# Attention and a quantised FFN: turning the quantised rows over by DMA, with PSUM banks for the FFN and P's transpose in halves

**Profiler page.** How to read it: one execution, slowest core, us unless ns; L and a number is a source line. 1 busy time by engine, 2 the same in 40 slices (tenths; PEclk the granted TensorE clock), 3 DMA queues, 4 the chain that set the end, 5 groups by cost and what they waited for, 6 DMA issues and landing times.

```text
span 2637.0 us, 34207 instructions; the slowest of 8 cores (2628.1 to 2637.0 us)
## 1 busy us (share of the span) xinstructions
PE 2563.0 (97%) x12692; PEld 1178.4 (45%) x12692; DVE 1287.7 (49%) x2695; ACT 548.8 (21%) x657; POOL 67.4 (3%) x118
## 2 busy tenths in 40 slices
PE   6989999999999999999989999999999999999996
PEld 2444444444444444444434444444444444444442
DVE  1311335555555555555542122555555555555555
ACT  0022122222222222222212111222222222222221
POOL 3000000000000000000010000000000000000000
PEclk9989999999999999999989999999999999999998
DMA  9941132333333333332276102223323233333321
GB/s 162 150 136 64 64 73 64 72 77 72 73 72 75 82 82 82 73 72 73 71 159 127 48 33 69 68 73 74 75 72 72 72 78 82 84 78 73 72 68 56
DMA packets 321202, 212.49 MB, mean 81 GB/s; under 512 B 269200, under 2 KB 285584, under 8 KB 320528
## 3 DMA queue, kind: packets, MB, share of 16 engines
q1 hardware_dynamic: 285936, 147.39, 23.7%
q0 software_dynamic: 26656, 46.14, 9.6%
q10 hardware_dynamic: 8448, 16.78, 1.7%
HBM read 113.82 MB, written 54.53 MB: 64 GB/s over the span
## 4 chain that ended last, share of the span: by engine, by line
PE 95%; DMA 2%; DVE 2%; ACT 1%; issue 1%; POOL 0%; DVEq 0%; ACTq 0%; SPq 0%; POOLq 0%
PE psO L315 34%; PE psS L306 33%; PE psS L272 8%; PE psS L285 8%; PE psO L337 8%; PE ps L257 2%; PE psT L325 1%; DMA VP<-w 1%; DMA gts<-GT 1%; PE ps L292 0%; ACT Pb L701 0%; DVE x L499 0%; ACT GT L672 0%; DVE scor L445 0%; POOL VP L151 0%
## 5 line engine op out<-in xcount | busy, mean ns | idle before, releaser
L315 PE MATMUL psO<-VP,PT 128*128 128x512 bf16 x4096 | 899.1, 380 | 8.8 <-DVE x L499 8.8
L306 PE MATMUL psS<-XT,qtt 128*128 128x512 bf16 x4096 | 903.9, 379 | 2.4 <-DVE csb L439 1.2
L315 PEld LDWEIGHTS psO<-VP,PT 128*128 128x128 bf16 x4096 | 401.8, 98 | 495.9 <-issue 15.8
L306 PEld LDWEIGHTS psS<-XT,qtt 128*128 128x128 bf16 x4096 | 398.1, 98 | 472.1 <-issue 3.4
L445 DVE TENSOR_SCALAR_CACHE_REDUCE scor<-psS,csb 128x1024 f32<-128x1024 f32 x256 | 327.8, 1282 | 301.6 <-PE psS L306 290.2
L701 ACT ACTIVATE Pb<-scor,stats 128x4096 bf16<-128x4096 f32 x64 | 237.4, 3709 | 518.3 <-DVE stats L458 518.3
L532 DVE SCALAR_TENSOR_TENSOR attn<-psO,stats,r2b 128x512 f32<-128x512 f32 x128 | 96.2, 751 | 434.4 <-PE psO L315 434.4
L285 PE MATMUL psS<-XT,Mb 128*128 128x512 bf16 x1024 | 232.4, 388 | 13.0 <-ACT GT L672 12.5
L337 PE MATMUL psO<-wqT,aqT 128*128 128x512 fp8e4 x1024 | 233.0, 381 | 6.2 <-ACT aqT L709 6.2
L272 PE MATMUL psS<-W,XT 128*128 128x512 bf16 x1024 | 226.3, 382 | 3.2 <-DVE VP L427 3.1
L427 DVE TENSOR_TENSOR VP<-psS,b4b 128x512 bf16<-128x512 f32 x128 | 88.4, 692 | 247.5 <-PE psS L272 247.4
(11 more groups left out here) (76 smaller groups left out, 845.9 us busy)
## 6 DMA issues: line engine op xcount, KB each, us to landing
r2b<-xt SPq DMA_DIRECT2D x64, 512.0 KB, 4.3
out<-x SPq DMA_DIRECT2D x64, 512.0 KB, 4.3
XT<-xf POOLq DMA_DIRECT2D x16, 1024.0 KB, 47.6
gts<-GT ACTq DMA_DIRECT2D x16, 1024.0 KB, 4.3
qtt<-gts POOLq DMA_DIRECT2D x64, 256.0 KB, 3.0
x<-wt SPq DMA_DIRECT2D x16, 512.0 KB, 4.3
VP<-w3t POOLq DMA_DIRECT2D x8, 256.0 KB, 15.4
VP<-w POOLq DMA_DIRECT2D x8, 256.0 KB, 16.9
```

The costliest lines, as they stand in the source:

```text
L306: mm = e.matmul(psS[:, j % 4, :], qtt[:, i % 2, c, :], XT[:, c, j * TBW:(j + 1) * TBW], start=(c == 0), stop=(c == 7))
L315: mm = e.matmul(psO[:, h, :], PT[:, t, :], VP[:, t, h * TBW:(h + 1) * TBW], start=(t == 0), stop=(t == LAST), skip_group_check=True)
```

**Starting point.**

| | us |
|---|---|
| median of 3 runs | 2637.75 (2632.6 to 2704.13) |
| the profiled execution's own time | 2638.58 |
| its span, slowest core | 2637.0 (cores 2628.1 to 2637.0) |
| TensorE matmul busy | 2563.0 (97%) |
| VectorE busy | 1287.7 (49%) |
| ScalarE busy | 548.8 (21%) |
| share of TensorE in the chain that ended last | 95% |
| TensorE clock granted, share of full | 0.99 |

**Task.**

```python
def attn(x, W1, b1, W2, b2, W3, b3, W4, b4):
    Q, K, V = x @ W1 + b1, x @ W2 + b2, x @ W3 + b3
    scores = einsum('bse,bte->bst', Q, K) / sqrt(1024)
    return einsum('bst,bte->bse', softmax(scores), V) @ W4 + b4

def ffn(x, weight):
    w_scale = mean(abs(weight)) + 1e-8
    w_quant = clip(round(weight / w_scale), -1, 1)
    a_scale = max(abs(x), axis=-1, keepdims=True) + 1e-8
    a_quant = round(clip(x / a_scale * 127, -128, 127))
    return einsum('bsi,oi->bso', a_quant, w_quant) * (w_scale * a_scale / 127)

x = layernorm(x + attn(x, ...))        # x: [16, 4096, 1024] float32
x = layernorm(x + ffn(x, weight))
```

**Modification.** The eight TensorE transposes of the quantised rows (quant_t) and ScalarE's copy of them (quant_copy) are replaced by a transposing DMA from aqb to aqT, issued by SyncE ahead of P's. The banks of psT and psC become psF, and the FFN writes there instead of into psO. P's transposing DMA becomes two of 16 blocks each: the first may start when the PV product has finished the first half of the keys in its second pass, and PV waits for each half. The column sums for the scores move from bank 5 to columns 64 and up of bank 6. The identity matrix and its load go.

```diff
@@ PSUM
-            psT = p2.enter_context(nc.psum_tensor("psT", [128, GSZ, 128], BF16))
-            psC = p2.enter_context(nc.psum_tensor("psC", [128, TBW], F32))
+            psF = p2.enter_context(nc.psum_tensor("psF", [128, 2, TBW], F32))
             psO = p2.enter_context(nc.psum_tensor("psO", [128, 2, TBW], F32))
@@ sync_program
                 for i in range(NST + 3):
+                    if 2 <= i < NST + 2:
+                        g = til(b, i - 2)
+                        e.wait_ge(v_aq, g + 1)
+                        if g:
+                            e.wait_ge(mm_f, 2 * g)
+                        e.dma_start_transpose(out=aqT[:], in_=aqb[i % 2][:]).then_inc(xp_a, 16)
                     if i < NST:
                         g = til(b, i)
                         e.wait_ge(a_exp, g + 1)
-                        if g:
-                            e.wait_ge(mm_pv, 8 * g)
-                        e.dma_start_transpose(out=PT[:], in_=Pb[:]).then_inc(xp_p, 16)
+                        for p in range(2):
+                            if g:
+                                e.wait_ge(mm_pv, 8 * g - 2 + 2 * p)
+                            e.dma_start_transpose(out=PT[:, 16 * p:16 * p + 16, :],
+                                                  in_=Pb[:, 2048 * p:2048 * p + 2048]
+                                                  ).then_inc(xp_p[p], 16)
@@ tensor_program, gproj
+                if b and k == 0:
+                    e.wait_ge(v_at, 2 * til(b, 0))
...
-                        mm = e.matmul(ps8[:, 5, t:t + 1], XT[:, c, t * 128:(t + 1) * 128],
+                        mm = e.matmul(ps8[:, 6, 64 + t:65 + t], XT[:, c, t * 128:(t + 1) * 128],
@@ tensor_program, pv, quant_t, ffn
             def pv(b, i, h, q):
-                if h == 0 and q == 0:
-                    e.wait_ge(xp_p, 16 * (til(b, i) + 1))
+                g = til(b, i)
+                if g and q == 0:
+                    e.wait_ge(v_at, 2 * g - 1 + h)
+                if h == 0 and q % 2 == 0:
+                    e.wait_ge(xp_p[q // 2], 16 * (g + 1))
...
-            def quant_t(b, i):
-                g = til(b, i)
-                e.wait_ge(v_aq, g + 1)
-                if g:
-                    e.wait_ge(a_aqt, g)
-                for c in range(8):
-                    mm = e.transpose(psT[:, c, :], aqb[i % 2][:, c * 128:(c + 1) * 128],
-                                     ident[:])
-                mm.then_inc(tr_a, 1)
...
             def ffn(b, i):
                 g = til(b, i)
-                e.wait_ge(a_aqt, g + 1)
-                e.wait_ge(v_at, 2 * (til(b, min(i + 1, LAST)) + 1))
+                e.wait_ge(xp_a, 16 * (g + 1))
                 if g:
                     e.wait_ge(v_r2, g)
                 for h in range(2):
                     for c in range(8):
-                        mm = e.matmul(psO[:, h, :], aqT[:, c, :], wqT[:, c, h * TBW:(h + 1) * TBW],
+                        mm = e.matmul(psF[:, h, :], aqT[:, c, :], wqT[:, c, h * TBW:(h + 1) * TBW],
                                       start=(c == 0), stop=(c == 7))
@@ tensor_program, the loop over tiles
                     if i:
-                        if i >= 2:
-                            e.wait_ge(v_at, 2 * til(b, i - 1))
-                        if i >= 3:
-                            e.wait_ge(v_r2, til(b, i - 3) + 1)
                         for h in range(2):
                             for q in range(NG):
                                 pv(b, i - 1, h, q)
-                    if i >= 2:
-                        quant_t(b, i - 2)
                 ffn(b, LAST - 2)
-                e.wait_ge(v_r2, til(b, LAST - 2) + 1)
...
-                quant_t(b, LAST - 1)
...
-                quant_t(b, LAST)
@@ scalar_program
-            def quant_copy(b, i):
-                g = til(b, i)
-                e.wait_ge(tr_a, g + 1)
-                if g:
-                    e.wait_ge(mm_f, 2 * g)
-                e.activation(out=aqT[:], in_=psT[:], func=AF.Identity, bias=0.0,
-                             scale=1.0).then_inc(a_aqt, 1)
```

More of the change, by code:

```diff
@@ L1 @@
 import numpy as np
-import ml_dtypes
 from contextlib import ExitStack
@@ L46, in build_nc @@
     b4h = nc.dram_tensor("b4h", [128, D], F32, kind="ExternalInput").ap()
-    idh = nc.dram_tensor("idh", [128, 128], BF16, kind="ExternalInput").ap()
     out = nc.dram_tensor("out", [B * S, D], F32, kind="ExternalOutput").ap()
@@ L68, in build_nc @@
         ld_res = sem("ld_res")
-        xp_p = sem("xp_p")
+        xp_p, xp_a = [sem("xp_p0"), sem("xp_p1")], sem("xp_a")
         st_out = [sem("st_out0"), sem("st_out1")]
@@ L74, in build_nc @@
         mm_s, mm_pv, mm_f = sem("mm_s"), sem("mm_pv"), sem("mm_f")
-        tr_a = sem("tr_a")
         v_step, v_const = sem("v_step"), sem("v_const")
@@ L85, in build_nc @@
         a_step, a_w, a_g = sem("a_step"), sem("a_w"), sem("a_g")
-        a_exp, a_aqt = sem("a_exp"), sem("a_aqt")
+        a_exp = sem("a_exp")
         a_rstd1, a_x1, a_rstd2 = sem("a_rstd1"), sem("a_x1"), sem("a_rstd2")
@@ L93, in build_nc @@
         GT = sb("GT", [128, 4, 8, 128], BF16)
-        ident = sb("ident", [128, 128], BF16)
         stats = sb("stats", [128, 128])
@@ L195, in sync_program @@
             for dst, src in ((b123[:, 0:8], bqh), (b123[:, 8:16], bkh), (b123[:, 16:24], bvh),
-                             (b4b[:], b4h), (ident[:], idh)):
+                             (b4b[:], b4h)):
                 e.dma_start(out=dst, in_=src).then_inc(ld_const, 16)
@@ L438, in cevac @@
                 e.wait_ge(mm_c, (b + 1) * NTB)
-                e.tensor_scalar(out=csb[:, b, :], in0=ps8[:, 5, 0:NST], scalar1=wst[:, 10:11],
+                e.tensor_scalar(out=csb[:, b, :], in0=ps8[:, 6, 64:64 + NST], scalar1=wst[:, 10:11],
                                 scalar2=None, op0=ADD).then_inc(v_c, 1)
@@ L498, in resid2 @@
                 e.wait_ge(a_x1, g + 1)
-                e.scalar_tensor_tensor(out=x1[i % 2][:], in0=psO[:, 0:2, :], scalar=st(s + 34),
+                e.scalar_tensor_tensor(out=x1[i % 2][:], in0=psF[:, 0:2, :], scalar=st(s + 34),
                                        op0=MUL, in1=x1[i % 2][:], op1=ADD).then_inc(v_r2, 1)
@@ L514, in quant @@
                 if g >= 2:
-                    e.wait_ge(tr_a, g - 1)
+                    e.wait_ge(xp_a, 16 * (g - 1))
                 e.tensor_scalar(out=aqb[i % 2][:], in0=attn[:], scalar1=C1, scalar2=-C1,
@@ L559, in vector_program @@
             e.wait_ge(v_step, n + 1)
-            e.wait_ge(ld_const, 80)
+            e.wait_ge(ld_const, 64)
             e.tensor_copy(out=b12[:], in_=b123[:, 0:16])
@@ L699, in exps @@
                 if g:
-                    e.wait_ge(xp_p, 16 * g)
+                    e.wait_ge(xp_p[0], 16 * g)
+                    e.wait_ge(xp_p[1], 16 * g)
                 e.activation(out=Pb[:], in_=scor[:], func=AF.Exp, scale=INV32,
                              bias=st(s + 9), accum_out=st(s + 10)).then_inc(a_exp, 1)
-            def quant_copy(b, i):
-                g = til(b, i)
-                e.wait_ge(tr_a, g + 1)
-                if g:
-                    e.wait_ge(mm_f, 2 * g)
-                e.activation(out=aqT[:], in_=psT[:], func=AF.Identity, bias=0.0,
-                             scale=1.0).then_inc(a_aqt, 1)
             def rstd2(b, i):
@@ L734, in scalar_program @@
                     exps(b, i)
-                    if i >= 2:
-                        quant_copy(b, i - 2)
                     if i >= 3:
@@ L739, in scalar_program @@
                 rstd1(b, LAST - 1)
-                quant_copy(b, LAST - 1)
                 rstd2(b, LAST - 2)
@@ L744, in scalar_program @@
                     gevac(b + 1, 0)
-                    quant_copy(b, LAST)
                     rstd2(b, LAST - 1)
@@ L798 @@
     b4h = np.ascontiguousarray(np.broadcast_to(bs[3], (128, D)))
-    idh = np.eye(128, dtype=ml_dtypes.bfloat16)
     if _NC_CACHE is None:
@@ L812 @@
             "wt": wt, "bqh": bqh, "bkh": bkh, "bvh": bvh, "b4h": b4h,
-            "idh": idh,
         })
```

**Forecast.** The prediction took TensorE to bound the kernel, at 97% of the span. Its terms, 28.8 + 8.8 + 3 - 3 = 38 us off 2637.75, gave 2600 us (1.4% less), range 2586 to 2620.

**After the run.** New time over old: 0.992, so faster.

| | before | after |
|---|---|---|
| median, us | 2633.56 | 2615.27 |
| ratio of after to before | | 0.992, 95% interval 0.9904 to 0.9936 |
| profiled execution, us | 2638.58 | 2612.78 |
| its span by core, us | 2628.1 to 2637.0 | 2581.1 to 2611.2 |

The kernel became 0.8% faster, some 21 us. The medians are over all eight executions of each kernel, while the ratio leaves out the two slow ones of each, in which the cores of a die ran at a lower granted clock. The page of after, on its slowest core: the span, the busy time, the chain that ended last, and the groups of PV and the FFN (busy us, mean ns | idle before, and what ended it).

A forecast was written before the change was run, and what follows sets the result against it.

The forecast's parts named there:

- four terms: Whole kernel: transposes 28.8 us, PV's residual wait 8.8, half the FFN's copy wait 3, less 3 for the last tile's DMA.
- TensorE's transposes leave the path: Steady loop: the eight transposes hold TensorE 0.45 us of each tile's 31.5 us period; 64 tiles save 28.8 us.
- PV no longer waits for the FFN's residual: Ends of the batches: PV's wait of 8.8 us falls away because the FFN no longer shares PV's banks.
- half of the FFN's wait for ScalarE's copy goes: Ends of the batches: of 6.2 us in four waits of the FFN on ScalarE's copy, half counted as saved, 3 us.
- The last tile's DMA: Last tile: its turning DMA costs an estimated 3 us beyond the transposes and copy, judged from the 4.75 us P's takes.
- In the loop the DMAs have room.: Loop: P's transpose takes 4.8 us, wanted about 17 us later; quantised rows, ready at 719.6, are wanted at 735.93.
- The strongest way to slower: Every tile: three transposes on one queue make PV wait some 1.5 us in each of 64, giving 2696 us; slower had 0.04.

**Why the prediction was right in direction and range, and 17 us off.**

The forecast was 2600 us, 38 us less, from four terms; 2615.27 us were measured, and by the ratio 0.992 the gain is 21 us.

- **The main cause of the gain: TensorE's transposes leave the path.** The forecast took 0.45 us a tile, 28.8 us in all, from the start times of one tile. Right: the loop over the tiles became 13 us shorter in both batches on every core (970.0 to 957.1). In a form of the changed kernel in which plain copies of the same bytes stand in for its transposing DMAs, eight matmuls of the same shape put back in 60 tiles made the time rise by 27.7 us, with the loops at 970.0 again.
- **PV no longer waits for the FFN's residual (8.8 us), and half of the FFN's wait for ScalarE's copy goes (3 us).** Right in kind, and the wait was worth more than its length. In before, PV behind it ran slower (core 2):

```profile
2587.26 15.66 PE L315 MATMUL psO<-VP,PT 128*128 128x512 bf16 x64 [4.41 <-DVE x L499]
```

The PV product takes 13.98 us elsewhere, and the granted clock was 0.57 of full on average from 2587 to 2591 us, behind the wait, and 1.00 after that; so some 6 us went with a wait of 4.4, which the sum didn't count. The end of the kernel became 7 us shorter or more. On the three cores that had no trouble the stretch between the batches, from the last scores of the first to the first of the second, took 274.5 to 276.6 us, against 281.7 to 285.5 before, though PV still waited 2.2 to 3.0 us for P's transpose there. The halves of P's DMA have their share: with plain copies and P's copy whole again, PV waited 3.4 to 5.9 us for it at the end of a batch, and the end of the kernel took 67 us in place of 61.
- **The last tile's DMA was priced at 3 us more than the transposes and copy that it replaces.** Too dear: from the end of the last PV product to the last FFN it was 15.9 us before and 16.5 after (core 2), 0.6 us more. Together the four terms come out near on a core without trouble: without the preamble, which varies by itself, the three such cores became 37 to 44 us faster, each against itself, where the sum had 38; the slowest core became 16.5 us faster.
- **"In the loop the DMAs have room."** Right for the loop, where the small transpose lands in 3.1 us and nothing waits for it. This is the step that failed, because the sum applied it to the ends as well and gave the last-but-two tile's small transpose no cost there. At the end of the first batch GpSimd reloads 2 MB of weights 1.8 us after that transpose is issued. In before the only transpose near it was P's, issued some 7 us after the reload; it kept PV waiting up to 7.0 us on five cores, where a wait of 4.4 us for the FFN's residual stood anyway. Now the FFN hangs on the small one, which is in flight when the reload starts. **The main cause of the lost part:** on the slowest core the transpose took 34.1 us in place of 3, and the FFN of that tile waited 25.4 us for it; on three cores where the transpose was nearly through when the reload's packets came (25 to 43 of its 1,024 packets left) it waited 0 us, and those cores ended at 2581 to 2584 us. A fourth with 28 packets left waited 6.7 us. The stretch between the batches came to 300.3 us on the slowest core, 24 more than on an undisturbed one. In all six executions behind the ratio the slowest core took 2603 us or more and the fastest 2579 to 2582, so it seems that with eight cores some core is hit each time.

That the measured time still lay in the range of 2586 to 2620 us is in part luck: the range had no term for this loss, and it was only wide enough for it.

That the reload is the partner is shown for plain copies: with them in place of the transposes the FFN still waited 5.2 to 8.1 us on five cores, and with the reload held back as well it waited at most 0.8 us on any. For the transposes themselves no run moved the reload; there the records alone speak, by which the transpose landed less than 0.6 us after the reload on each of the five cores. That the transposes make it worse is shown by a run: with plain copies of the same bytes and row size at the same place the worst wait fell from 25.4 to 8.1 us, the reload landed in at most 14.3 us in place of 32.2, and the kernel took 2597.8 us (0.9868 of before, interval 0.9849 to 0.9888, clear of the changed kernel's 0.9904 to 0.9936). Holding the reload back as well gained some 2 us, not clear of noise, since it then delayed the store of a finished tile and through it the next projection, by 4 to 6 us.

The strongest way to slower, three transposes on one queue costing PV 1.5 us a tile, did not come: PV waited 0 us on the slowest core, and on no core in the loop.

A wait costs more than its length. On the slowest core the granted clock was 0.50 of full from 1320 to 1330 us, which is the lower of the two levels (1.2 GHz), after TensorE had stood still since 1306; the FFN that followed took 5.27 us in place of 3.62.

Queues that take turns on a DMA engine would explain a part of what the plain copies did. The Trainium skill, page "DMA: Bandwidth & Descriptors", section "Queues, rings and completion order", says that each DMA engine takes turns between the queues that have work for it, and switches at packet borders. The trace with plain copies agrees in part: on five cores the copy landed 13.8 to 16.7 us after its issue, 0.5 to 0.8 us after the reload; but on a sixth, where 576 of its 1,024 packets were left when the reload's came, it landed after 5.2 us all the same. The same page, section "Rules for kernel authors", says in its row on transposes that "A transpose next to ordinary DMAs needs nothing"; that row is about keeping the data whole, and this case's trace shows that the time isn't spared, 34.1 us beside 3.1.

Open stays why a transpose crawls where a copy doesn't. On the slowest core most of the transposes' packets of 256 bytes took under 100 ns beside the reload, as in the loop (18 to 22 ns), but a fifth were longer, most of these by their length about one or two of the reload's packets (0.6 and 1.2 us); with plain copies none took over 38 ns on any core. In the worst 2 us the reload's packets came at a sixth of their pace on an undisturbed core without being longer (614 ns). That would fit engines that wait for each other at every step of the transpose, but no run here shows it. All three transposing DMAs of a tile were replaced together, so the part of P's, which stand in the queue behind the small one, is open too, and so is that of the 1 MB load of the next x block, which landed later on the five cores that were hit (9.6 to 17.3 us, against 8.7 to 9.0). Whether smaller packets in the reload, or a later reload, would mend it with the transposes in place was not tried.

**What to carry to other kernels.**

When a DMA takes over work that TensorE did, its price isn't its median landing but its landing in the worst company: list what else is issued within a few microseconds of it at each stage border, above all large reloads, and look at the view of the cores, since the slowest of eight decides. By this case a transposing DMA should be through before a bulk load starts (not tried here with the transposes in place), and moving the load has to be checked for the next store or load that it then holds up. What a whole chain of small TensorE work costs is read from start to start of its neighbours, and that reading held here: 0.45 us a tile read, 0.46 measured when the work was put back.

**What the runs showed of the hardware.**

- A transposing DMA of 256 KB, 3.1 us in the loop, took 15.3 to 34.1 us on five of eight cores when a 2 MB load in 16 KB packets began before it was through, with half of a 1 MB transpose behind it; the load took 13.3 to 32.2 us there and 10.6 to 11.5 on the other three. A plain copy of the same bytes took 13.8 to 16.7 us on five cores in that company and left the load at 10.8 to 14.3.
- Beside that load 348 of 1,796 of the transposes' 256 B packets on one core took over 100 ns, up to 3.0 us and mostly about 0.6 or 1.2 us; of the plain copies' packets none took over 38 ns.
- Behind a wait of 4.4 us a PV product took 15.66 us in place of 13.98, and the granted clock was 0.57 on average in the first 4 us (core 2 of before).
- The granted clock fell to 0.57 and 0.50 in the two stretches of 10 us in which TensorE was idle (core 1 of after; the columns are the stretch and its us, the busy us of PE, PEld, DVE, ACT and POOL, granted clock, DMA share and GB/s):

```profile
1310.00:1320.00 10.00, 0.00 (x0) 0.00 (x0) 3.21 (x15) 0.99 (x4) 0.00 (x0) 0.57 1.04 90
1320.00:1330.00 10.00, 0.00 (x0) 0.00 (x0) 0.00 (x0) 0.00 (x0) 0.00 (x0) 0.50 1.25 78
```

The DMA engines show as fully occupied there (a share of 1 or more) and moved 78 to 90 GB/s; on core 2 they moved 214 to 245 GB/s from 1290 to 1310 us.
